# A Perceiver block on one core: the cross-attention loop of TensorE regrouped in double slots

## The diff under test

In each pair TensorE, and with it ScalarE, now works in four double slots. TensorE makes both score groups of the double slot, then both transpose groups, then (in the last one) the projection, then the `beside` steps, then both groups of value products. The `beside` steps of an odd slot move one double slot back. ScalarE copies both transposed banks before the exponential of the double slot. VectorE keeps single slots, but takes the low part of the transposes one slot later (`i - 3` in place of `i - 2`), and both halves of the head's sum after its last drain.

```diff
+            def score_slot(m, a, i):
+
+                b, h, par = a // G, i // 4, a % 2
+                if i == 0:
+                    pe.wait_ge(q_split_ready, m + 1)
+                wait_above(pe, scores_drained, 8 * m + i - 1, 8 * a + i - 1)
...
+                pe.matmul(dst, qh, ctxT_hi[:, b, keys], start=True, stop=False)
+                pe.matmul(dst, qh, ctxT_lo[:, b, keys], start=False, stop=False)
+                mm = pe.matmul(dst, ql, ctxT_hi[:, b, keys], start=False, stop=True)
+                mm.then_inc(scores_ready, 1)
+
+            def turn_slot(m, a, i):
+
+                d = 1 if i >= 2 else 2
+                t = (i - 2) % 8
+
+                if live(a - d) or live(a - (1 if i >= 4 else 2)):
+                    wait_above(pe, lo_ready, 8 * m + i - 11, 8 * a + i - 11)
+                if live(a - d):
+                    if t % 4 == 0:
+
+                        pe.wait_ge(exps, 4 * (m - d) + 3 + t // 4)
+                    for j in range(4):
+                        kb, h = 2 * t + j // 2, j % 2
+                        mm = pe.transpose(bank(4 + t % 2)[:, j * P:(j + 1) * P],
+                                          probs[:, (a - d) % 2, h, kb * P:(kb + 1) * P], ident[:, :])
+                    mm.then_inc(pT_ready, 1)
+
+            def value_slot(m, a, i):
+
+                d = 1 if i >= 4 else 2
+                t = (i - 4) % 8
+                if live(a - d):
...
+                    for j in range(2):
...
+                        pe.matmul(u_bank, ch, hi, start=(kb == 0), stop=False)
+                        pe.matmul(u_bank, ch, lo, start=False, stop=False)
+                        mm = pe.matmul(u_bank, cl, hi, start=False, stop=(kb == KB - 1))
+                    if t == 7:
+                        mm.then_inc(u_ready, 1)
+
             def body(m, a):
...
-                for i in range(8):
+                for k in range(4):
+                    two = (2 * k, 2 * k + 1)
                     if live(a):
...
+                        for i in two:
+                            score_slot(m, a, i)
+
...
+                    for i in two:
+                        turn_slot(m, a, i)
+                    if k == 3 and live(a - 2):
...
-                    run_steps(pe, pe_step, beside('pe', m, i))
+                    if k == 0:
+                        if isinstance(m, int):
+                            run_steps(pe, pe_step, beside('pe', m - 1, 7))
+                    else:
+                        run_steps(pe, pe_step, beside('pe', m, 2 * k - 1))
+                    run_steps(pe, pe_step, beside('pe', m, 2 * k))
+                    for i in two:
+                        value_slot(m, a, i)
...
             pair_loop(pe, body)
+            run_steps(pe, pe_step, beside('pe', PAIRS + 1, 7))
...
-                for i in range(8):
+                for k in range(4):
+                    two = (2 * k, 2 * k + 1)
...
+                    for i in two:
+                        d = 1 if i >= 2 else 2
+                        t = (i - 2) % 8
                         if live(a - d):
...
+                            act.wait_ge(pT_ready, 8 * m + i - 9)
+                            act.activation(pT_hi[:, t % 4, :], bank(4 + t % 2), ACT.Copy).then_inc(hi_ready, 1)
+                    d, h, half = (1, 1, k) if k < 2 else (0, 0, k - 2)
+                    if live(a - d):
...
                 for i in range(8):
-                    d = 1 if i >= 2 else 2
-                    t = (i - 2) % 8
-                    if i == 7 and live(a - 2):
-                        add_head(m, a, 0)
                     if live(a):
-
-
 
                         dve.wait_ge(scores_ready, 8 * m + i + 1)
                         wait_above(dve, exps, 4 * m + i // 2 - 3, 4 * a + i // 2 - 3)
                         wait_above(dve, scores_drained, 8 * m + i, 8 * a + i)
+                    d = 1 if i >= 3 else 2
+                    t = (i - 3) % 8
                     if live(a - d):
-                        dve.wait_ge(hi_ready, 8 * m + i - 9)
+                        dve.wait_ge(hi_ready, 8 * m + i - 10)
                         dve.tensor_tensor(pT_lo[:, t % 4, :], bank(4 + t % 2), pT_hi[:, t % 4, :].bitcast(f32),
                                           ALU.subtract).then_inc(lo_ready, 1)
...
                     if i == 7 and live(a - 2):
+                        add_head(m, a, 0)
                         add_head(m, a, 1)
```

More of the change, by code:

```diff
@@ L954, in _ @@
             banks_free(0, 1)
+            def score_slot(m, a, i):
[3 more added lines that the diff above has]
+                wait_above(pe, scores_drained, 8 * m + i - 1, 8 * a + i - 1)
+                dst = bank(i % 2)
+                keys = slice((i % 4) * 512, (i % 4 + 1) * 512)
+                qh, ql = qs_hi[:, par, h * P:(h + 1) * P], qs_lo[:, par, h * P:(h + 1) * P]
+                pe.matmul(dst, qh, ctxT_hi[:, b, keys], start=True, stop=False)
+                pe.matmul(dst, qh, ctxT_lo[:, b, keys], start=False, stop=False)
+                mm = pe.matmul(dst, ql, ctxT_hi[:, b, keys], start=False, stop=True)
+                mm.then_inc(scores_ready, 1)
@@ new lines, in value_slot @@
+            def value_slot(m, a, i):
+                d = 1 if i >= 4 else 2
+                t = (i - 4) % 8
+                if live(a - d):
+                    b = (a - d) // G
+                    u_bank = bank(6 + (a - d) % 2, 2 * P)
+                    for j in range(2):
+                        kb = 2 * t + j
+                        hi, lo = pT_hi[:, t % 4, j * 2 * P:(j + 1) * 2 * P], pT_lo[:, t % 4, j * 2 * P:(j + 1) * 2 * P]
+                        ch, cl = ctx_hi[:, b * KB + kb, :], ctx_lo[:, b * KB + kb, :]
+                        pe.matmul(u_bank, ch, hi, start=(kb == 0), stop=False)
[3 more added lines that the diff above has]
+                        mm.then_inc(u_ready, 1)
@@ L956, in body @@
             def body(m, a):
-                par = a % 2
                 if a == 1:
@@ L978, in body @@
                     if a == 0:
-                        wprime_step(i)
-                    if a == 1 and i == 7:
+                        for i in two:
+                            wprime_step(i)
+                    if a == 1 and k == 3:
                         pe.wait_ge(wprime_ready, G)
-                    d = 1 if i >= 2 else 2
-                    t = (i - 2) % 8
-                    if live(a - d) or live(a - (1 if i >= 4 else 2)):
-                        wait_above(pe, lo_ready, 8 * m + i - 11, 8 * a + i - 11)
@@ L988, in body @@
[L988 to L1012, removed]
@@ L1013, in body @@
-                    if i == 6 and live(a - 2):
+                    for i in two:
+                        turn_slot(m, a, i)
+                    if k == 3 and live(a - 2):
                         b = (a - 2) // G
@@ L1067, in body @@
                     act.wait_ge(ctx_split, 8)
-                for i in range(8):
+                for k in range(4):
+                    two = (2 * k, 2 * k + 1)
                     if a == 0:
[L1070 to L1080, removed]
+                        for i in two:
+                            act.wait_ge(wprime_pe, i + 1)
+                            act.activation(wprime[:, 2 * i:2 * i + 2, :].rearrange("p g c -> p (g c)"), bank(2 + i % 2), ACT.Copy)\
+                                .then_inc(wprime_ready, 1)
+                    if k == 2 and live(a - 2):
@@ L1081, in body @@
                         act.wait_ge(u_ready, m - 1)
                         act.activation(u_s[:, :], bank(6 + a % 2, 2 * P), ACT.Copy).then_inc(u_copied, 1)
-                    if i in (0, 3, 5, 7):
-                        d, h, half = (0, 0, (i - 5) // 2) if i >= 5 else (1, 1, i // 3)
+                    for i in two:
+                        d = 1 if i >= 2 else 2
+                        t = (i - 2) % 8
                         if live(a - d):
[L1087 to L1092, removed]
@@ L1093, in body @@
-                    run_steps(act, act_step, beside('act', m, i))
+                            act.wait_ge(pT_ready, 8 * m + i - 9)
+                            act.activation(pT_hi[:, t % 4, :], bank(4 + t % 2), ACT.Copy).then_inc(hi_ready, 1)
+                    d, h, half = (1, 1, k) if k < 2 else (0, 0, k - 2)
+                    if live(a - d):
+                        par, c = (a - d) % 2, 2 * h + half
+                        act.wait_ge(nb_ready, 2 * (m - d) + h + 1)
+                        act.activation(probs[:, par, h, half * 1024:(half + 1) * 1024],
+                                       scores[:, h, half * 1024:(half + 1) * 1024], ACT.Exp,
+                                       bias=neg_max[:, par, h:h + 1], scale=SCALE,
+                                       accum_out=row_sum[:, par, c:c + 1]).then_inc(exps, 1)
@@ L1095, in _ @@
+                    for i in two:
+                        run_steps(act, act_step, beside('act', m, i))
             pair_loop(act, body)
```

## The computation

```python
def cross_attention(h, ctx, Wq, Wk, Wv, Wo):        # h = layernorm(x): 2 x 128 x 256, ctx: 2 x 2048 x 128
    q = (h @ Wq), k = (ctx @ Wk), v = (ctx @ Wv)    # 16 heads of 128, k and v 8 heads, repeated twice
    scores = einsum('bhtd,bhsd->bhts', q, k) / sqrt(128)
    attn = softmax(scores, axis=-1)                 # over 2048 keys
    out = einsum('bhts,bhsd->bhtd', attn, v)
    return out.reshape(B, T, 16 * 128) @ Wo
x = x + cross_attention(layernorm(x), ctx, ...)
x = x + self_attention(layernorm(x), ...)           # 16 heads of 16, rotary, causal
x = x + experts(layernorm(x), ...)                  # 8 experts, the best 2 weighted
```

## The kernel as it stood

| what | value |
|---|---|
| median of 3 runs | 387.62 us (387.43 to 387.71) |
| span of the profiled execution | 386.6 us |
| TensorE (PE) busy | 368.6 us, 95% |
| VectorE (DVE) busy | 275.6 us, 71% |
| ScalarE (ACT) busy | 219.0 us, 57% |
| chain that ended last | PE 87%, DVE 5%, DMA 2%, ACT 2% |
| transposes, L994 | x512, 272 ns each |
| low parts, L1193 (DVE) | x128, 691 ns each |
| granted TensorE clock | 0.9 or more in all slices but one |

### Profiler output for the unedited kernel

The page is one execution under the profiler, slowest core; times in us unless marked ns, Lnnn a source line. Parts: engine busy times, 40 slices in busy tenths (PEclk is TensorE's granted clock), DMA queues, the critical chain, the costliest instruction groups (busy, mean ns, idle before and its releaser), DMA issues.

```text
span 386.6 us, 7076 instructions
## 1 busy us (share of the span) xinstructions
PE 368.6 (95%) x2436; PEld 323.2 (84%) x2436; DVE 275.6 (71%) x781; ACT 219.0 (57%) x479; POOL 56.9 (15%) x107
## 2 busy tenths in 40 slices
PE   2899989999999999999999999999999999989995
PEld 1777869999998989889898898888898997877994
DVE  3865557777777787878785976866578756794864
ACT  1535466556665666566655564776555754474542
POOL 2534011011010110110202220335000001200000
PEclk9999999999999999999999999999999999989999
DMA  7990620000000000000000000000000019100000
GB/s 223 346 305 2 217 85 0 2 0 3 0 0 0 0 0 0 0 2 1 3 0 2 1 3 0 2 0 3 2 0 3 0 33 335 70 1 2 1 15 14
DMA packets 12300, 16.15 MB, mean 42 GB/s; under 512 B 984, under 2 KB 7912, under 8 KB 12272
## 3 DMA queue, kind: packets, MB, share of 16 engines
q1 hardware_dynamic: 11360, 14.94, 11.8%
q10 hardware_dynamic: 912, 0.85, 0.7%
HBM read 15.53 MB, written 0.26 MB: 41 GB/s over the span
## 4 chain that ended last, share of the span: by engine, by line
PE 87%; DVE 5%; DMA 2%; ACT 2%; issue 1%; SPq 1%; POOL 0%; DVEq 0%
PE ps L994 14%; PE ps L974 8%; PE ps L1008 7%; PE ps L1009 7%; PE ps L1010 7%; PE ps L975 7%; PE ps L976 7%; PE ps L749 7%; PE ps L915 4%; PE ps L1019 4%; PE ps L765 3%; DMA wq_s<-in_L_xattn_Wq_dram 2%; PE ps L679 2%; PE ps L705 2%; PE ps L951 2%; PE ps L923 2%
## 5 line engine op out<-in xcount | busy, mean ns | idle before, releaser
L1193 DVE TENSOR_TENSOR pT_lo<-ps,pT_hi 128x512 fp32r<-128x512 f32 x128 | 88.5, 691 | 64.7 <-ACT pT_hi L1079 61.7
L1079 ACT ACTIVATE pT_hi<-ps 128x512 fp32r<-128x512 f32 x128 | 76.4, 597 | 99.7 <-PE ps L994 94.7
L1008 PE MATMUL ps<-pT_hi,ctx_hi 128*128 128x256 f32 x256 | 82.4, 322 | 0.0
L994 PEld LDWEIGHTS ps<-ident,probs 128*128 128x128 f32 x512 | 63.3, 140 | 17.1 <-ACT probs L1089 0.8
L994 PE MATMUL ps<-ident,probs 128*128 128x128 f32 x512 | 76.8, 272 | 0.7 <-ACT probs L1089 0.7
L1199 DVE CUSTOM_DVE_ANT_0 scores<-ps,mask_bias,row_max 128x512 f32<-128x512 f32 x96 | 71.3, 743 | 4.9 <-PE ps L976 4.8
L1089 ACT ACTIVATE probs<-scores,neg_max 128x1024 f32<-128x1024 f32 x64 | 73.1, 1143 | 0.1
L1010 PE MATMUL ps<-pT_hi,ctx_lo 128*128 128x256 f32 x256 | 71.9, 281 | 0.0
L1009 PE MATMUL ps<-pT_lo,ctx_hi 128*128 128x256 f32 x256 | 71.9, 281 | 0.0
L974 PE MATMUL ps<-ctxT_hi,qs_hi 128*128 128x512 f32 x128 | 57.5, 449 | 1.6 <-DVE row_max L1199 1.4
L975 PE MATMUL ps<-ctxT_lo,qs_hi 128*128 128x512 f32 x128 | 50.5, 394 | 0.0
(11 more groups left out here) (158 smaller groups left out, 490.5 us busy)
## 6 DMA issues: line engine op xcount, KB each, us to landing
gu_b<-_L_ffn_gate_up_proj_dram SPq DMA_DIRECT2D x5, 512.0 KB, 8.1
wq_s<-in_L_xattn_Wq_dram SPq DMA_DIRECT2D x4, 512.0 KB, 7.9
wo_s<-in_L_xattn_Wo_dram SPq DMA_DIRECT2D x1, 2048.0 KB, 10.9
gu_a<-_L_ffn_gate_up_proj_dram SPq DMA_DIRECT2D x3, 512.0 KB, 4.8
down_b__105<-in_L_ffn_down_proj_dram SPq DMA_DIRECT2D x6, 256.0 KB, 6.7
ctx_s<-in_ctx_dram SPq DMA_DIRECT2D x2, 512.0 KB, 8.6
w_qkv_s<-in_L_attn_w_qkv_dram SPq DMA_DIRECT2D x1, 768.0 KB, 4.3
mask_u<-in_mask_BxS_bf_dram ACTq DMA_DIRECT2D x1, 512.0 KB, 5.5
```

The lines of the kernel that those rows point to most:

```text
L994: mm = pe.transpose(bank(4 + t % 2)[:, j * P:(j + 1) * P], probs[:, (a - d) % 2, h, kb * P:(kb + 1) * P], ident[:, :])
L1008: pe.matmul(u_bank, ch, hi, start=(kb == 0), stop=False)
L1079: act.activation(pT_hi[:, t % 4, :], bank(4 + t % 2), ACT.Copy).then_inc(hi_ready, 1)
L1193: dve.tensor_tensor(pT_lo[:, t % 4, :], bank(4 + t % 2), pT_hi[:, t % 4, :].bitcast(f32), ALU.subtract).then_inc(lo_ready, 1)
```

## A guess before measuring

The prediction took TensorE to bound the loop. From 387.6 us it took 0.8 us for fewer switches and added 1.8 us of new waits: 388.6 us, range 385.9 to 391.8.

## On the chip

Change in run time: +1.1%.

The kernel became slower: 391.96 us (391.92 to 394.17, 4 runs) against 387.60 us, ratio 1.0113 with a 95% interval of 1.0085 to 1.0141. The profiled execution spans 390.2 us, 3.6 us more than before. The granted clock does not explain it: its mean is 0.996, before 0.995.

A forecast was written before the change was run, and what follows sets the result against it.

The forecast's parts named there:

- Switching between f32 and rounded products costs almost nothing: TensorE's loop: an f32 neighbour costs the rounded products close to nothing, 0.007 to 0.02 us per switch.
- Its other ground: TensorE's loop: plain pairs start a matmul whenever the one before has streamed; page slices show 90% busy or more throughout.
- The gain is 0.5 to 1.5 us: TensorE's loop: 64 to 80 of 144 switches gone, at 0.007 to 0.02 us each, gain 0.5 to 1.5 us.
- a rest of 0.007 to 0.02 us per switch: TensorE, transposes to value products: switch cost; the trace has 0.56 us, four transposes and one value product account for 0.553.
- In plain pairs that just fits: Second transpose group of a double slot: VectorE's low part is seen at 1.64 us, TensorE wants it at 1.71 us.
- About eight self-attention steps hold TensorE, 1 to 4 us: Second batch's pairs: VectorE's steps hold TensorE 0.3 to 0.7 us each, some hidden; 1 to 4 us includes loop end.
- The end of the loop: Coarser end of the loop: new waits, given no size of their own within the 1 to 4 us.
- the sum's 1.8 us of new waits: Whole kernel: 1.8 us added in 387.6 - 0.8 + 1.8 = 388.6 us, for new waits put at 1 to 4 us.

## Looking back

### Why the kernel became slower, and where the prediction went wrong

**The main cause.** Grouped, the second transpose group of a double slot needs a bank back that VectorE's low part must have read: that of the second group of the double slot before. VectorE took this low part only behind its wait for the new double slot's first scores, and so it came too late: TensorE was held between the fourth and the fifth transpose. (Pairs 2 to 7 run in a loop over a register; all others are written out, with constants in their waits.) By the distances between starts this cost 2.2 us in the looped pairs 2 to 7, 1.2 us in the pairs that carry self-attention steps and 2.4 us in the last pair and the closing passes, 5.8 us in all. In the kernel before the same measure gives under 0.2 us. With the low part made to come earlier in all three (loop written out, low part before the wait for the scores, old place in the closing passes) and TensorE's grouping kept as it is, the holds are 1.5 us and the kernel took 1.0004 of the time before (0.9983 to 1.0026), where the change had taken 1.0113 (1.0085 to 1.0141). At an equal mean granted clock of 0.991 the same shows: 394.2 us after the change (one execution), 389.1 to 390.2 us before it and 389.0 to 389.5 us with the low part earlier.

The holds add up to more than the 3.6 us by which the span grew, because other things gave some of it back: 0.4 us in the first two pairs and 1.4 us in the tail, of which 0.8 us is the low clock in the profiled execution of the kernel before. The pairs with self-attention steps grew by only 0.8 us, with 1.2 us of holds and a new wait of 0.7 us for ScalarE. What gave it back there and in the first two pairs was not taken apart.

**"Switching between f32 and rounded products costs almost nothing": right.** This was the ground for giving the change little. Its other ground, that the slices of the page show TensorE 90% busy or more from start to end, holds for the looped and plain pairs; elsewhere some slices show 80 to 89%, and the first and the last less. In pairs 8 and 9, where nothing is held, a pair takes 15.66 us in double slots against 15.59 us in single slots, with half the switches. The granted clock is 1.00 in both. View of the stretches: the stretch, then length, busy time and count of PE, PEld, DVE, ACT, POOL, clock, DMA. First before the change, two pairs:

```profile
79.25:94.84 15.59, 15.59 (x110) 14.08 (x109) 12.01 (x30) 9.56 (x19) 1.48 (x3) 1.00 0.01 2
157.41:173.00 15.59, 15.59 (x110) 14.08 (x109) 12.10 (x30) 9.56 (x19) 1.48 (x4) 1.00 0.00 1
```

and after it, a looped and a written-out pair:

```profile
79.30:95.30 16.00, 16.00 (x110) 14.25 (x109) 12.19 (x31) 9.33 (x17) 1.47 (x3) 1.00 0.00 2
159.30:174.97 15.67, 15.67 (x110) 14.32 (x109) 12.09 (x31) 9.12 (x17) 1.47 (x3) 1.00 0.01 2
```

The two rows of before are alike, looped or not; after the change the looped pair is 0.33 us longer, and PE's busy share is 100% in all four: the busy column can't show the hold. The granted clock stayed at 1.00, the level of 2.4 GHz, with eight transposes in a row. The Trainium skill ("TensorE: Matmul & The Clock Gate", Part 4: PE-mode transpose) says that a 128x128 bf16 transpose took about 275 ns in the context of one kernel. The f32 transposes of this trace are recorded with nearly the same, 272 to 275 ns, but in a stream they start 0.109 us apart.

**"The gain is 0.5 to 1.5 us": wrong in size and sign.** The gain was worked out from a rest of 0.007 to 0.02 us per switch, the difference of rounded stamps. In its place the pairs without holds got 0.07 us longer. From the first value product to the next scores a double slot takes 1.518 us. Two single ones take 2 x 0.794 = 1.588 us, and as each holds 0.08 us of a start recorded early, which the double slot has once, 1.506 us was to be expected. The 12 value products in a row therefore run at 0.120 us each, the 6 in a row at 0.119 us. That is 0.012 us in a double slot and 0.05 of the 0.07 us of a pair. Why it is so, no run tells.

**"In plain pairs that just fits": wrong for six of the pairs, and this is the step that failed.** The prediction said: low part 0.82 us into the slot, ready and seen at 1.64 us, wanted at 1.71 us. The 0.82 us is the start of VectorE's drain in a single, written-out slot before the change, and it was laid on all pairs. In the written-out pairs the low part started at 0.90 us and ended at 1.59 us, and the fifth transpose starts at 1.39 + 4 x 0.11 = 1.83 us (the prediction had counted three distances and not four): there it fits, with 0.24 us to spare. In the looped pairs the targets of the waits are computed from the loop's register. VectorE has four waits before the low part, the one for the scores first and three more behind it, and the low part started 1.14 us into the double slot. It ended at 1.14 + 0.69 = 1.83 us, the very moment at which the fifth transpose would start. That transpose's recorded start came 0.06 us later and the sixth another 0.06 us late, 0.12 us in all: the time that TensorE's stream lost between the low part's end and going on. Three such holds in a pair, in six pairs, are 2.2 us. The fourth double slot has none: its distance from first transpose to projection is the unheld 0.87 us. With the scores' wait put last and nothing else altered, the looped pairs fell from 16.00 to 15.67 us and the span by 1.8 us; with the loop written out they fell to the same 15.66 us.

The trace shows where the 0.24 us between 0.90 and 1.14 us went. In the looped double slot of 99.12 us three sequencer instructions of VectorE stand between the announced scores and the low part, at 100.02, 100.11 and 100.18 us, with the low part at 100.26 us. View by line, 99.9 to 100.3 us (durations in ns, then starts in us):

```profile
L272 DVEq ALU_OP  x1: 40/40/40, 100.0 to 100.0; - x1
L272 DVEq EVENT_SEMAPHORE  x1: 21/21/21, 100.1 to 100.1; - x1
L1207 DVEq ALU_OP  x1: 40/40/40, 100.2 to 100.2; - x1
```

L272 is the line of the helper for the waits for exponentials and drained scores, L1207 the wait for the high part. In the written-out double slot of 182.37 us there are two, at 182.84 and 182.90 us, over before the scores are ready, and the low part follows with nothing between. The Trainium skill ("Perfetto Trace Analysis", Identifying Dependency Chains) says that an instruction that waits on several engines may have EventSemaphore instructions put before it, with the further conditions; this trace agrees, with 0.07 to 0.09 us from one such instruction's start to the next.

**"About eight self-attention steps hold TensorE, 1 to 4 us": right in mechanism, too many steps.** VectorE comes late to the low part when it has a step before it. There were five such holds in pairs 10 to 14, of 0.05 to 0.57 us, 1.2 us in all, and with the low part ahead of the wait for the scores they fell to 0.6 us and these pairs shortened from 96.0 to 94.8 us. The prediction did not have the 0.7 us that TensorE waits there for ScalarE's copy of transposed self-attention probabilities (`p1T`), a wait that the kernel before does not have.

**The end of the loop was named and not sized.** It was put under the same 1 to 4 us, of which the sum took 1.8 us. It alone held TensorE for 2.4 us, and its stretch became 2.2 us longer. The largest hold, 0.86 us, stands behind VectorE's sums of both halves of a head, which the change had put together behind the last drain of a pair. In the closing passes the double slot is short (no scores), so VectorE and ScalarE have less time under it, and the low part, moved one slot later for pairs that have scores, stood behind the steps of the slot for nothing. Moved back there, the holds of the end fell from 2.2 to 0.9 us. In all, the sum's 1.8 us of new waits stood against 5.8 us of holds: 2.2 us in looped pairs, where it had none, 2.4 us at the end and 1.2 us beside the self-attention steps.

### What to carry to other kernels

When a producer is grouped, write down for each group which consumer must be done before its second half, and from which event that consumer starts; compare the two moments in every kind of pass there is (looped, written out, with side work, without the main work), not in the plainest one. Where a buffer comes back just in time, put the wait for the event that comes last behind the waits that are long fulfilled, above all where their targets are computed in a loop. A busy share of 100% can hide a tenth of a microsecond of waiting in each group; the distance between starts shows it.

### What the runs showed of the hardware that was not expected

- Waits with targets from a loop register, standing between the awaited event and the instruction, delayed VectorE by 0.24 us (1.14 against 0.90 us), 0.07 to 0.09 us for each sequencer instruction. Placed ahead of the awaited event they cost nothing that shows (looped pairs 15.67 us, written-out pairs 15.66 us).
- Twelve rounded value products in a row of 256 columns ran at 0.120 us each, six in a row at 0.119 us.
- The mean granted clock differs between executions of one kernel: in 15 executions of the kernel before it was 0.991 to 1.000, with 389.1 to 390.2 us at 0.991 and 387.5 to 387.8 us at 1.000. In the profiled executions the low stretches lie in the tail behind the last projection (0.53 from 343 to 345 us before the change). Spans of kernels that differ by 1 us can't be compared by their ends alone; the start of one instruction ahead of that stretch, with the same work before it in both, is the better mark here.
